# Window attention in float32 tiles instead of bfloat16 parts: a two-layer hybrid block on eight cores

## The chip, the cores and the metric

One Trainium2 chip, all eight cores (NeuronCores), each with its own 4 of the 32 images and a full copy of the weights. Nothing is exchanged between cores. The time is that of the slowest core, in microseconds (us).

## What is computed

The reference, cut to what matters here (x is 32 x 16 x 16 x 96, 12 heads of 8 channels, windows of 8 x 8 = 64 tokens):

```python
x = x + window_attention(groupnorm32(x))       # softmax(q k^T / sqrt(8)) v per window and head, then proj
t = tokens(x)                                  # 32 images of 256 tokens, 96 channels
t = t + linear_attention(layernorm(t))         # 512 groups of 16 in shape; k, v features, gauss mask, proj
t = t + moe(layernorm(t))                      # 4 experts 96 -> 384 -> 96, exact gelu, top 2 of 4 by softmax gate
```

The change touches the first line only: q, k and v of the window attention, its scores, the softmax and P times V. Softmax is taken with the row maximum subtracted, and q and k must keep float32 accuracy.

## The kernel before

The program is written out by hand: each engine has one in-order list of steps, one call per step with the image b (0 to 3) and, for attention, the pair of windows p (0, 1) as arguments; g = 2b + p counts the eight pairs. Semaphores order steps of different engines. Loops are only inside a step. So a step that waits holds all that stands behind it on its engine. The lists are at the end of each engine's block: PE from line 859, ACT from 1172, DVE from 1593, POOL (GpSimd) from 520, SP (SyncE, which issues all DMAs) from 385.

Front, for each image: `x_transpose` (PE, L582) to channels x tokens, `copy_xT` (ACT), `gn_stats_of`, `gmean`, `gn_spread_of`, `gvar`, `gn_var_of`, POOL's `gn_rstd_of`, and `gn_apply` (DVE, L1364) that writes the normalised image xh. `q_proj` and `k_proj` (PE, L597, L605) multiply by the 96 columns each of wqkv0; `v_proj` (L616) gives token-major values.

Then q and k are each cut into three bfloat16 parts, whose sum is the float32 number: ACT's `first_part` (L1060), DVE's `rest_of` (L1371), ACT's `second_part` (L1064), DVE's `third_part` (L1376). Six products of parts keep the accuracy of float32. To have them in one matmul, `spread` (SP, L356) stores the parts to DRAM, repeated by slot, and `pack` (L370) loads them back, so that q_packed and k_split hold 6 products x 8 channels x 2 = 96 rows for a pair of heads. POOL clears k_split (`clear_keys`, L417) so that each head meets only its own channels. `scores_of` (L652, matmuls L662) takes 12 bfloat16 matmuls for a pair of windows (96 rows, 64 tokens, 128 columns). `maxima` (DVE, L1384) reduces over PSUM, `max_parts` (L1393, L1395) cuts the maxima in two parts, `max_transpose` (PE, L673) turns them, and ACT's `pack_max` (L1095) writes them into 24 spare rows of q_packed; the keys have ones there (`pad_keys`, L1301). `shifted_scores` (L687) repeats the products transposed, keys as rows, with the maximum already subtracted, 24 matmuls; `exp_probs` (ACT, L1103); `pv` (L701) with the values as stationary operand (a column of ones gives the sums), output channel-major; `copy_o` (ACT, L1110), `oT1` (PE, L714) turns that to tokens, `normalise` (DVE, L1403), `oT2` (L721) turns it back, `y0` projects (L731). Behind it follows the linear attention: h1 (`h1_transpose`), `kv` (L744), `attn_sum`, `attn_times_proj`, `fold`, `y1`, h2 (`h2_transpose`), `gate` (L795) for the image.

Experts, from `up(0, 0)` (PE list, line 986): two tiles of two images, each with 12 chunks: `up` (L825, L834, L835), two gelus on ACT (L1168, L1169), `hidden_rest` (DVE, L1568), `down` (L845 to L847), `mix_expert` (L1579), `add_expert` (L1586). `up(0, 0)` waits for the weights of the experts, which POOL rounds and cuts in two parts (`round_weights`, `rest_weights`, L501, L510), and for the mixing shares of images 0 and 1. The tails of images 2 and 3 run between the chunks. The experts' four weight loads leave SP one by one behind the `pack` of each image.

PE's list holds 188 fillers (`keep_busy`, L624: identity times identity, 256 columns, result unused), called as `busy_until_scores`, `busy_until_shifted` and `busy_until_experts`.

## Time and profile before

| | us |
|---|---|
| runs: median (lowest to highest of 2) | 144.23 (143.85 to 144.61) |
| profiled execution, its own time | 142.44 |
| its span on the slowest core (core 2) | 140.4 |
| busy in the span: PE / DVE / ACT / POOL | 110.9 / 92.6 / 71.4 / 41.4 |
| spans of the eight cores | 135.0 to 140.4 |

How to read it: the span goes from the first to the last instruction of the core that took longest; the execution's own time has what lies around it too. Busy is the time in which an engine had an instruction under way. PEld is TensorE's load of the stationary operand, which overlaps with its matmuls. A matmul's own duration holds its way through the array, so for the cost of a row of matmuls one takes the distance from the first start to the start of what follows.

### The profile page before, as it was taken

Reading aid. Unit: us, or ns where it says so; the run is one execution under the profiler, and the core shown is the slowest. Engines: PE = TensorE matmul, PEld = TensorE weight load, DVE = VectorE, ACT = ScalarE, POOL = GpSimd, SP = SyncE. Lnnn points to the kernel's source line nnn. Section 1 sums busy time; section 2 is a strip of 40 time slices with the busy share of each in tenths; the row PEclk is TensorE's granted clock in tenths of the full one; section 3 lists DMA queues with packets and bytes.
Section 4 is the critical chain, followed back from the end, with each engine's and each line's share of the span. In section 5 each row is a group of like instructions: output and inputs, shape, how many; then the busy total and the mean of one; then the engine's idle time right before and its main releaser. Section 6 shows DMA issues by size and latency. Waiting matters only on the chain.

```text
span 140.4 us, 2945 instructions; the slowest of 8 cores (135.0 to 140.4 us)
## 1 busy us (share of the span) xinstructions
PE 110.9 (79%) x1089; PEld 79.1 (56%) x1089; DVE 92.6 (66%) x271; ACT 71.4 (51%) x140; POOL 41.4 (30%) x70
## 2 busy tenths in 40 slices
PE   1119988599269996999559999997889999499951
PEld 0115665467157763887457777864556565365631
DVE  1877858363233799485336847868667997796991
ACT  3104024037216536527701855199998979198800
POOL 7670291050004086028022371014303228000000
PEclk9999999959856998699977999999999999999999
DMA  3601339822781511222710000034000000053011
GB/s 41 171 23 49 98 63 229 227 69 91 174 274 36 162 59 47 69 59 89 185 67 0 5 0 7 0 112 114 0 5 0 0 0 0 0 138 91 2 56 56
DMA packets 7552, 10.07 MB, mean 72 GB/s; under 512 B 689, under 2 KB 5938, under 8 KB 7346
## 3 DMA queue, kind: packets, MB, share of 16 engines
q1 hardware_dynamic: 7538, 9.89, 26.6%
q8 instruction: 8, 0.13, 0.4%
q14 instruction: 6, 0.05, 0.1%
HBM read 7.12 MB, written 2.77 MB: 70 GB/s over the span
## 4 chain that ended last, share of the span: by engine, by line
PE 44%; DVE 20%; issue 13%; ACT 9%; DMA 5%; POOL 4%; POOLq 3%; DVEq 0%; ACTq 0%
PE ps L624 13%; DMA stage<-mix_dram 4%; PE ps L701 3%; PE ps L662 3%; ACT hidden L1168 3%; POOLq L62 3%; ACT hidden_part L1169 2%; PE ps L687 2%; PE ps L597 2%; DVE xh L1364 2%; POOL gn_rstd L474 1%; PE ps L616 1%; PE ps L714 1%; PE ps L731 1%; PE ps L834 1%
## 5 line engine op out<-in xcount | busy, mean ns | idle before, releaser
L624 PE MATMUL ps<-ident_b 128*128 128x256 bf16 x188 | 31.1, 304 | 0.0
L624 PEld LDWEIGHTS ps<-ident_b 128*128 128x128 bf16 x188 | 18.9, 109 | 4.8 <-issue 0.7
L1168 ACT ACTIVATE hidden<-ps,params 128x512 f32<-128x512 f32 x24 | 16.6, 691 | 4.5 <-PE ps L847 3.3
L1568 DVE TENSOR_TENSOR hidden_part<-hidden,hidden_part 128x512 fp32r<-128x512 f32 x24 | 16.1, 689 | 1.0 <-ACT hidden_part L1169 0.9
L1169 ACT ACTIVATE hidden_part<-ps,params 128x512 fp32r<-128x512 f32 x24 | 16.5, 689 | 0.0
L1384 DVE TENSOR_REDUCE neg_max<-ps 128x12 f32<-128x768 f32 x8 | 7.6, 955 | 11.0 <-PE ps L662 10.9
L662 PE MATMUL ps<-k_split,q_packed 96*64 96x128 bf16 x96 | 5.4, 263 | 8.7 <-issue 8.7
L1095 ACT ACTIVATE q_packed<-ps 24x768 bf16<-24x768 bf16 x8 | 6.4, 803 | 8.5 <-PE ps L673 8.4
L1060 ACT ACTIVATE parts<-ps 96x256 bf16<-96x256 f32 x8 | 3.0, 377 | 14.9 <-PE ps L597 13.6
L845 PE MATMUL ps<-hidden_part,down_part 128*96 128x512 f32 x24 | 10.1, 423 | 0.5 <-DVE hidden_part L1568 0.3
L834 PE MATMUL ps<-in_a,up_a 128*128 128x512 f32 x24 | 10.5, 439 | 0.0
L662 PEld LDWEIGHTS ps<-k_split,q_packed 96*64 96x64 bf16 x96 | 3.9, 134 | 10.6 <-issue 10.5
L846 PE MATMUL ps<-hidden_part,down_part 128*96 128x512 f32 x24 | 9.5, 394 | 0.0
L847 PE MATMUL ps<-hidden_part,down_part 128*96 128x512 f32 x24 | 9.5, 394 | 0.0
L835 PE MATMUL ps<-in_b,up_b 128*128 128x512 f32 x24 | 9.4, 393 | 0.0
L484 POOL TENSOR_TENSOR ln_rstd<-ln_var,minus_half 128x2 f32<-128x2 f32 x4 | 3.6, 906 | 18.6 <-DVE ln_var L1464 18.6
L1103 ACT ACTIVATE probs<-ps 128x768 f32<-128x768 f32 x8 | 6.4, 806 | 3.2 <-PE ps L687 3.2
L479 POOL TENSOR_TENSOR ln_rstd<-ln_var,minus_half 128x2 f32<-128x2 f32 x4 | 2.8, 710 | 16.7 <-DVE ln_var L1421 16.7
L474 POOL TENSOR_TENSOR gn_rstd<-gn_var,minus_half 96x1 f32<-96x1 f32 x4 | 3.0, 745 | 14.8 <-DVE gn_var L1360 14.8
L597 PE MATMUL ps<-xh,wqkv 97*96 97x256 f32 x8 | 3.4, 515 | 3.5 <-DVE xh L1364 3.5
L701 PE MATMUL ps<-probs,v_heads 128*32 128x64 f32 x192 | 6.0, 245 | 0.0
L1138 ACT ACTIVATE attn_proj<-ps 96x96 f32<-96x96 f32 x4 | 1.0, 245 | 9.9 <-PE ps L764 9.9
(171 smaller groups left out, 250.3 us busy)
## 6 DMA issues: line engine op xcount, KB each, us to landing
stage<-mix_dram SPq DMA_DIRECT2D x2, 768.0 KB, 5.1
parts_dram<-parts SPq DMA_DIRECT2D x8, 144.0 KB, 3.8
q_packed<-parts_dram SPq DMA_DIRECT2D x8, 144.0 KB
k_split<-parts_dram SPq DMA_DIRECT2D x8, 144.0 KB
parts_dram<-parts SPq DMA_DIRECT2D x8, 96.0 KB, 3.8
stage<-w_a SPq DMA_DIRECT2D x1, 768.0 KB, 9.1
stage<-w_b SPq DMA_DIRECT2D x1, 768.0 KB, 8.4
stage<-w_down SPq DMA_DIRECT2D x1, 576.0 KB, 7.2
```

Source lines behind the costliest of these rows:

```text
L624: pe.matmul(ps[:, bank, 0:FILL], ident_b[:, :], ident_b[:, :].unsqueeze(1).broadcast_to([128, FILL // 128, 128]), start=True, stop=True)
L662: last = pe.matmul(s_ps[w2 * T:(w2 + 1) * T, hp // 3, 2 * (hp % 3):2 * (hp % 3) + 2, :], q_packed[b % 2][0:KROWS, hp, at:at + T], k_split[ ...
L701: last = pe.matmul(o_ps[third * VW:(third + 1) * VW, r * N + w * T:r * N + (w + 1) * T], v_heads[b % 2][:, w, hp, :], probs[g % 2][:, hp, ...
L834: pe.matmul(up_bank(t, n), up_a[:, e, cols], in_a[t][:, :], start=False, stop=False)
L835: pe.matmul(up_bank(t, n), up_b[:, e, cols], in_b[t][:, :], start=False, stop=True).then_inc(up_ready, 1)
L845: pe.matmul(down_ps[e % 2], w[0], h[0][:, :], start=c == 0, stop=False)
L846: pe.matmul(down_ps[e % 2], w[1], h[0][:, :], start=False, stop=False)
L847: pe.matmul(down_ps[e % 2], w[0], h[1][:, :], start=False, stop=c == CH - 1).then_inc(down_done, 1)
L1168: act.activation(hidden[n % 4][:, :], up_bank(t, n), ACT.Gelu, bias=bias).then_inc(hidden_ready, 1)
L1169: act.activation(hidden_parts[n % 4][0][:, :], up_bank(t, n), ACT.Gelu, bias=bias)\
L1384: dve.tensor_reduce(neg_max[g % 2][:, :].rearrange("p (b h) -> p b h", b=2), s_ps, AX.X, ALU.max, negate=True).then_inc(neg_max_ready, 1)
L1568: dve.tensor_tensor(hidden_parts[n % 4][1][:, :], hidden[n % 4][:, :], hidden_parts[n % 4][0][:, :].bitcast(F32), ALU.subtract).then_inc(h ...
```

## The change

- q and k are projected to 128 rows each: two sides of 64 (6 heads each), with 8 rows ahead and 8 behind the 48 channels. The weights of these rows are set by DVE (`set_pads`); rows 2 to 7 of q are 0 and those of k are 1.
- k is laid out as k_heads: 6 copies per side, each with one head's rows and its row of ones, the rest 0. For images 0 and 1 DVE makes them by a mask (`mask_keys`, with `head_mask`'s columns); for images 2 and 3 ACT copies k to SBUF and SP moves the rows over the old ones by 12 DMAs an image (`place_keys`).
- Scores: 4 float32 matmuls on 64x64 tiles of the array per pair of windows. The maxima are turned in float32 (a 128x128 transpose) into rows 2 to 7 of both sides, and DVE adds them to q there (`shift_queries`); `shifted_scores` keeps 24 matmuls, now float32 on 64x64 tiles.
- P times V: P is the stationary operand, the result has tokens as rows; `copy_o` and `oT1` go, `normalise` reads PSUM.
- The bfloat16 parts, their way through DRAM, `max_parts`, `pack_max`, `clear_keys`, `select_heads` and `pad_keys` go.
- The four expert loads leave right behind the first loads; POOL's weight steps start earlier in its list.
- Fillers: 188 become 36 (3, 7, 4, 1 up to image 2, 1 and 3 behind max_transpose(3, 1), 16 and 1 ahead of the experts). All lists are rearranged. In PE's: k_proj(2), y0(0), max_transpose(1, 1), v_proj(2), shifted_scores(1, 1), x_transpose(3), scores_of(2, 0); and k_proj(3), oT2(1), attn_times_proj(0), scores_of(2, 1), shifted_scores(2, 0), fold(0), scores_of(3, 0). Behind the start of the experts, `h2_transpose(3)` and `gate(3)` stand one chunk of `up` earlier (before up(0, 9), and before up(0, 11) instead of behind it), ACT's steps for them before gelu(0, 9) where they stood up to gelu(0, 11), and DVE does add_expert, mix_expert and hidden_rest in another order; the steps themselves are the same.

```diff
...
-            def spread(b):
...
-            def pack(b, s):
...
+            def place_keys(b):
+
+                sp.wait_ge(k_copied, b - 1)
+                sp.wait_ge(shifted_ready, NP * (b - 1))
+                for g in range(2):
+                    for j in range(HG):
+                        rows = slice(g * SIDE + HD + j, g * SIDE + HD + HG * HD, HG)
+                        load(k_heads[b % 2][rows, j, :], k_sb[b % 2][rows, :], k_placed[b])
 
             load(x_in[:, 0, :, :], x[:, 0, :, :], x_loaded[0])
-            load(wqkv0[:, :], w_first, first_loaded)
+            load(wqkv0[:, 0:2 * QR].rearrange("p (g r) -> p g r", g=4)[:, :, HD:HD + HG * HD],
+                 w_first[:, 0:2 * C].rearrange("p (g r) -> p g r", g=4), first_loaded)
+            load(wqkv0[:, 2 * QR:2 * QR + C], w_first[:, 2 * C:3 * C], values_loaded)
...
-            for b in range(NB):
-                spread(b)
-                pack(b, 0)
-                pack(b, 1)
-                load(*experts[b], experts_loaded[b])
+            for i in range(4):
+                load(*experts[i], experts_loaded[i])
+            place_keys(2)
...
             def k_proj(b):
                 pe.wait_ge(xh_ready, b + 1)
                 if b >= 2:
-                    pe.wait_ge(q_rest, b + 1)
+                    pe.wait_ge(q_copied, b + 1)
                 elif b:
-                    pe.wait_ge(k_rest, b)
-                pe.matmul(qk_ps[b][1], wqkv0[:, C:2 * C], xh[b][:, :], start=True, stop=True).then_inc(k_ready, 1)
+                    pe.wait_ge(k_masked, NP)
+                else:
+                    pe.wait_ge(first_loaded, 16)
+                    pe.wait_ge(pads_set, 4)
+                pe.wait_ge(ones_set, b + 1)
+                pe.matmul(k_ps[b], wqkv0[:, QR:2 * QR], xh[b][:, :], start=True, stop=True).then_inc(k_ready, 1)
 
...
             def scores_of(b, p):
 
                 g = NP * b + p
-                if p == 0:
-                    pe.wait_ge(packed_loaded[b][0], 32)
-                    pe.wait_ge(packed_loaded[b][1], 32)
+                if b < 2:
+                    pe.wait_ge(k_masked, g + 1)
+                elif p == 0:
+                    pe.wait_ge(k_placed[b], 16 * NH)
+                pe.wait_ge(q_copied, b + 1)
                 pe.wait_ge(neg_max_ready, g)
-                for hp in range(HP):
-                    for w2 in range(2):
-                        at = (2 * p + w2) * T
-                        last = pe.matmul(s_ps[w2 * T:(w2 + 1) * T, hp // 3, 2 * (hp % 3):2 * (hp % 3) + 2, :],
-                                         q_packed[b % 2][0:KROWS, hp, at:at + T],
-                                         k_split[b % 2][0:KROWS, :, hp, at:at + T], start=True, stop=True)
+                for w2 in range(2):
+                    tokens = slice((2 * p + w2) * T, (2 * p + w2 + 1) * T)
+                    for side in range(2):
+                        rows = slice(side * SIDE, (side + 1) * SIDE)
+                        last = pe.matmul(s_ps[w2 * T:(w2 + 1) * T, side, :, :], q_sb[b][rows, tokens],
+                                         k_heads[b % 2][rows, :, tokens], start=True, stop=True)
                 last.then_inc(scores_ready, 1)
 
             def max_transpose(b, p):
                 g = NP * b + p
-                pe.wait_ge(max_part2, g + 1)
-                pe.wait_ge(max_packed, g)
-                if g == 0:
-                    pe.wait_ge(ident_ready, 1)
-                pe.transpose(max_ps, neg_max_parts[g % 2][:, :], ident_b[:, :]).then_inc(max_ready, 1)
+                pe.wait_ge(neg_max_ready, g + 1)
+                pe.wait_ge(probs_ready, g)
+                pe.transpose(max_ps, neg_max[g % 2][:, :], ident[:, :]).then_inc(max_ready, 1)
 
             def shifted_scores(b, p):
 
                 g = NP * b + p
-                pe.wait_ge(max_packed, g + 1)
-                pe.wait_ge(probs_ready, g)
-                if p == 0 and b < 2:
-                    pe.wait_ge(kpad_set, b + 1)
-                for hp in range(HP):
-                    for w2 in range(2):
-                        tokens = slice((2 * p + w2) * T, (2 * p + w2 + 1) * T)
-                        at = (hp % 3) * TP + w2 * T
+                pe.wait_ge(q_shifted, g + 1)
+                for w2 in range(2):
+                    tokens = slice((2 * p + w2) * T, (2 * p + w2 + 1) * T)
+                    for i in range(HG // 2):
                         for odd in range(2):
-                            last = pe.matmul(pT_ps[odd * T:(odd + 1) * T, hp // 3, at:at + T],
-                                             k_split[b % 2][:, odd, hp, tokens], q_packed[b % 2][:, hp, tokens],
-                                             start=True, stop=True)
+                            for side in range(2):
+                                rows = slice(side * SIDE, (side + 1) * SIDE)
+                                last = pe.matmul(pT_ps[odd * T:(odd + 1) * T, side, i * TP + w2 * T:i * TP + (w2 + 1) * T],
+                                                 k_heads[b % 2][rows, 2 * i + odd, tokens],
+                                                 q_shift[g % 2][rows, w2 * T:(w2 + 1) * T], start=True, stop=True)
                 last.then_inc(shifted_ready, 1)
 
             def pv(b, p):
+
                 g = NP * b + p
                 pe.wait_ge(probs_ready, g + 1)
                 pe.wait_ge(v_copied, b + 1)
-                pe.wait_ge(o_copied, b)
-                for w2 in range(2):
-                    w = 2 * p + w2
-                    for hp in range(HP):
-                        third, r = hp % 3, hp // 3
-                        last = pe.matmul(o_ps[third * VW:(third + 1) * VW, r * N + w * T:r * N + (w + 1) * T],
-                                         v_heads[b % 2][:, w, hp, :], probs[g % 2][:, hp, w2 * T:(w2 + 1) * T],
+                if b and p == 0:
+                    pe.wait_ge(o_norm_ready, b)
+                for hp in range(HP):
+                    for w2 in range(2):
+                        at = p * NH + 4 * (hp % 3) + hp // 3
+                        last = pe.matmul(o_ps[w2 * T:(w2 + 1) * T, at:at + 3:2, :],
+                                         probs[g % 2][:, hp, w2 * T:(w2 + 1) * T], v_heads[b % 2][:, 2 * p + w2, hp, :],
                                          start=True, stop=True)
                 last.then_inc(pv_done, 1)
 
...
-            def oT1(b):
-                pe.wait_ge(o_copied, b + 1)
+            def oT2(b):
...
+            def copy_q(b):
+                act.wait_ge(q_ready, b + 1)
+                act.activation(q_sb[b][:, :], q_ps, ACT.Copy).then_inc(q_copied, 1)
+
+            def copy_k(b):
+                act.wait_ge(k_ready, b + 1)
+                act.activation(k_sb[b % 2][:, :], k_ps[b], ACT.Copy).then_inc(k_copied, 1)
-            def pack_max(b, p):
...
-            def copy_o(b):
...
+            def set_pads():
+
+                pads = wqkv0[:, 0:2 * QR].rearrange("p (g r) -> p g r", g=4)
+                dve.memset(pads[:, :, SIDE - HD:SIDE], 0.0).then_inc(pads_set, 1)
+                dve.memset(pads[:, 0:2, 0:HD], 0.0).then_inc(pads_set, 1)
+                dve.memset(pads[0:C, 2:4, 0:HD], 0.0).then_inc(pads_set, 1)
+                dve.memset(pads[C:C + 1, 2:4, 0:HD], 1.0).then_inc(pads_set, 1)
+
+            def head_mask():
+
+                dve.wait_ge(pool_const, 4)
+                own = ident[:, :].rearrange("p (s r) -> p s r", s=2)[:, :, 2:2 + (HD + 1) * HG]\
+                    .rearrange("p s (d j) -> p j s d", j=HG)
+                dve.tensor_reduce(head_rows_of[:, :], own, AX.XY, ALU.add).then_inc(head_rows_ready, 1)
...
+            def mask_keys(b, p):
+
+                dve.wait_ge(k_ready, b + 1)
+                if b == 0 and p == 0:
+                    dve.wait_ge(head_rows_ready, 1)
+                cols = slice(p * TP, (p + 1) * TP)
+                dve.tensor_tensor(k_heads[b][:, :, cols], k_ps[b][:, cols].unsqueeze(1).broadcast_to([QR, HG, TP]),
+                                  head_rows_of[:, :].unsqueeze(2).broadcast_to([QR, HG, TP]), ALU.mult)\
+                    .then_inc(k_masked, 1)
 
             def maxima(b, p):
                 g = NP * b + p
                 dve.wait_ge(scores_ready, g + 1)
                 if g >= 2:
-                    dve.wait_ge(max_part2, g - 1)
-                dve.tensor_reduce(neg_max[g % 2][:, :].rearrange("p (b h) -> p b h", b=2), s_ps, AX.X, ALU.max,
-                                  negate=True).then_inc(neg_max_ready, 1)
-
-            def max_parts(b, p):
+                    dve.wait_ge(max_ready, g - 1)
+                else:
+                    dve.wait_ge(max_cleared, g + 1)
+                dve.tensor_reduce(neg_max[g % 2][:, :].rearrange("p (b h) -> p b h", b=2)[:, :, 2:2 + HG], s_ps, AX.X,
+                                  ALU.max, negate=True).then_inc(neg_max_ready, 1)
+
+            def shift_queries(b, p):
+
                 g = NP * b + p
-                own_max, own_parts = neg_max[g % 2], neg_max_parts[g % 2]
-                dve.wait_ge(neg_max_ready, g + 1)
+                dve.wait_ge(max_ready, g + 1)
                 if g >= 2:
-                    dve.wait_ge(max_ready, g - 1)
-                dve.tensor_copy(own_parts[:, 0:NH], own_max[:, :]).then_inc(max_part1, 1)
-                dve.wait_ge(max_part1, g + 1)
-                dve.tensor_tensor(own_parts[:, NH:2 * NH], own_max[:, :], own_parts[:, 0:NH], ALU.subtract)\
-                    .then_inc(max_part2, 1)
+                    dve.wait_ge(shifted_ready, g - 1)
+                dve.tensor_tensor(q_shift[g % 2][:, :], q_sb[b][:, p * TP:(p + 1) * TP], max_ps, ALU.add)\
+                    .then_inc(q_shifted, 1)
...
             def normalise(b):
 
-                dve.wait_ge(oT1_ready, b + 1)
-                dve.reciprocal(o_rden[b][:, :], oT1_ps[:, :, HD]).then_inc(o_rden_ready, 1)
+                dve.wait_ge(pv_done, NP * (b + 1))
+                dve.reciprocal(o_rden[b][:, :], o_ps[:, :, HD]).then_inc(o_rden_ready, 1)
                 dve.wait_ge(o_rden_ready, b + 1)
-                dve.tensor_tensor(o_norm[b][:, :, :], oT1_ps[:, :, 0:HD],
+                dve.tensor_tensor(o_norm[b][:, :, :], o_ps[:, :, 0:HD],
                                   o_rden[b][:, :].unsqueeze(2).broadcast_to([128, NP * NH, HD]), ALU.mult)\
                     .then_inc(o_norm_ready, 1)
```

## Rows read from the trace of the kernel before

**Rows 1.** The chain that ended last: start us, us, what

```profile
8.43 2.13 DVE xh L1364
10.61 1.18 PE ps L597 x2
...
36.13 3.68 issue
...
66.63 0.68 PE ps L744 x4
...
68.86 2.77 issue
...
91.75 1.28 ACT L1168
...
106.65 0.23 PE ps L834
```

**Rows 2.** Stretches: length; busy us of PE, PEld, DVE, ACT, POOL; PEclk; DMA share; GB/s

```profile
0.00:8.40 8.40, 1.59 (x6) 1.02 (x6) 3.94 (x14) 1.66 (x2) 5.61 (x16) 1.00 0.45 93
8.40:91.50 83.10, 69.45 (x886) 51.96 (x886) 51.31 (x166) 33.17 (x75) 26.25 (x49) 0.90 0.33 88
91.50:140.40 48.90, 39.85 (x197) 26.09 (x197) 37.33 (x92) 36.56 (x64) 9.56 (x6) 1.00 0.15 41
...
39.80:43.50 3.70, 3.69 (x46) 2.92 (x47) 1.30 (x3) 1.73 (x5) 1.19 (x3) 0.50 0.61 187
```

**Rows 3.** Costliest groups, shapes apart: busy us, mean ns | idle before

```profile
L624 PE MATMUL ps<-ident_b 128*128 128x256 bf16 x188 | 31.1, 304 | 0.0
...
L1384 DVE TENSOR_REDUCE neg_max<-ps 128x12 f32<-128x768 f32 x8 | 7.6, 955 | 11.0 <-PE ps L662 10.9
...
L1371 DVE TENSOR_TENSOR rest<-ps,parts 96x256 f32<-96x256 f32 x8 | 3.3, 415 | 3.0 <-ACT parts L1060 3.0
...
L1376 DVE TENSOR_TENSOR parts<-rest,parts 96x256 bf16<-96x256 f32 x8 | 3.2, 415 | 0.5 <-ACT parts L1064 0.5
...
L1395 DVE TENSOR_TENSOR neg_max_parts<-neg_max,neg_max_parts 128x12 bf16<-128x12 f32 x8 | 2.4, 294 | 0.3
...
L1393 DVE CAST neg_max_parts<-neg_max 128x12 bf16<-128x12 f32 x8 | 2.1, 266 | 0.2
```

**Rows 4.** SyncE's issues in order of time, and one landing time

```profile
12.22 0.35 SPq L362 DMA_DIRECT2D parts_dram<-parts  x1
...
16.75 1.57 SPq L354 DMA_DIRECT2D q_packed<-parts_dram  x2
...
mix_dram<-mixT SPq DMA_DIRECT2D x2, 8.0 KB, 1.3
```

**Rows 5.** TensorE's matmuls in order of time: start us, us, what

```profile
60.95 0.67 PE L616 MATMUL ps<-wqkv,xh 97*64 97x48 f32 x16
61.55 0.69 PE L731 MATMUL ps<-params,oT_sb 97*128 97x96 f32 x4
62.17 0.57 PE L687 MATMUL ps<-q_packed,k_split 120*64 120x64 bf16 x24
62.67 1.27 PE L624 MATMUL ps<-ident_b 128*128 128x256 bf16 x10
63.87 0.65 PE L701 MATMUL ps<-probs,v_heads 128*32 128x64 f32 x24
64.44 0.39 PE L624 MATMUL ps<-ident_b 128*128 128x256 bf16 x2
...
91.57 0.50 PE L825 MATMUL ps<-in_c,up_c 32*128 32x512 f32 x4
92.01 0.50 PE L834 MATMUL ps<-in_a,up_a 128*128 128x512 f32 x1
```

**Rows 6.** VectorE in order of time, beside GpSimd's weight rests

```profile
52.28 0.92 DVE L1393 CAST neg_max_parts<-neg_max 128x12 bf16<-128x12 f32 x1
```

**Rows 7.** ScalarE in order of time, in the second half of the experts

```profile
122.92 0.69 ACT L1168 ACTIVATE hidden<-ps,params 128x512 f32<-128x512 f32 x1 [2.91 <-PE ps L847]
```

More of the change, by code:

```diff
@@ L710, in oT1 @@
                 else:
[L711 to L719 removed]
+                    pe.wait_ge(k_masked, 2 * NP)
                 for p in range(NP):
@@ L861, in _ @@
             gvar(0)
+            k_proj(0)
             q_proj(0)
-            k_proj(0)
+            filler_there()
+            busy_until_shifted(0, 3)
+            scores_of(0, 0)
+            v_proj(0)
             x_transpose(1)
-            busy_until_scores(0, 6)
+            max_transpose(0, 0)
+            scores_of(0, 1)
+            shifted_scores(0, 0)
             gmean(1)
-            busy_until_scores(0, 5)
+            busy_until_scores(2, 7)
             gvar(1)
-            busy_until_scores(0, 11)
+            max_transpose(0, 1)
@@ L870, in _ @@
+            pv(0, 0)
+            shifted_scores(0, 1)
+            k_proj(1)
             q_proj(1)
-            k_proj(1)
-            v_proj(0)
-            busy_until_scores(0, 1)
+            busy_until_shifted(2, 4)
             x_transpose(2)
-            busy_until_scores(0, 19)
+            scores_of(1, 0)
             gmean(2)
-            busy_until_scores(0, 6)
-            scores_of(0, 0)
+            v_proj(1)
+            pv(0, 1)
+            max_transpose(1, 0)
             gvar(2)
-            v_proj(1)
@@ L892, in _ @@
[L892 to L905 removed]
             y0(0)
             max_transpose(1, 1)
[L908 to L909 removed]
+            v_proj(2)
@@ L923, in _ @@
-            max_transpose(2, 0)
-            busy_until_shifted(4, 5)
-            attn_sum(0)
-            oT1(1)
-            busy_until_shifted(4, 2)
-            attn_times_proj(0)
+            attn_sum(0)
+            max_transpose(2, 0)
+            k_proj(3)
+            oT2(1)
+            attn_times_proj(0)
+            scores_of(2, 1)
+            shifted_scores(2, 0)
+            fold(0)
+            scores_of(3, 0)
             max_transpose(2, 1)
-            busy_until_shifted(4, 4)
@@ L931, in _ @@
-            fold(0)
-            oT2(1)
-            busy_until_shifted(4, 3)
             y1(0)
-            v_proj(3)
             y0(1)
-            shifted_scores(2, 0)
-            busy_until_scores(6, 10)
             pv(2, 0)
-            busy_until_scores(6, 3)
+            shifted_scores(2, 1)
+            scores_of(3, 1)
+            max_transpose(3, 0)
             h2_transpose(0)
             h1_transpose(1)
-            shifted_scores(2, 1)
-            busy_until_scores(6, 3)
+            shifted_scores(3, 0)
@@ new lines, in _ @@
+            gn_stats_of(1)
+            square_offsets()
+            ones_values(0)
+            ones_rows(2)
+            sum_lam()
+            maxima(0, 1)
+            gn_spread_of(1)
+            keep_lam()
+            gn_var_of(1)
+            shift_queries(0, 1)
+            ones_rows_tail(0)
+            ones_rows(3)
+            ones_values(1)
+            gn_apply(1)
+            mask_keys(1, 0)
+            mask_keys(1, 1)
+            gn_stats_of(2)
+            maxima(1, 0)
+            gn_spread_of(2)
@@ L1665, in _ @@
             norm1(1)
+            shift_queries(3, 0)
+            maxima(3, 1)
             rest_in_b(0)
```

572 lines of the change are left out of this document (198 added, 374 removed).

## The prediction, made before the changed kernel ran

> **What bounds the kernel now.** I read the stretches first, then the chain, the groups, and the instructions in order of time around the groups that change. The profiled execution took 142.44 us, of which 140.4 us are span; 2.0 us lie around it. The span splits at 91.5 us, where the experts' first matmuls start, just ahead of the first gelu's table load (91.75) [rows 1]. Behind the cut (48.9 us) the experts run: ACT 36.6 us and PE 39.9 us busy [rows 2], ACT doing two gelus per chunk. Ahead of it lies the attention of four images. There DVE is busy 51.3 of 83.1 us, ACT 33.2, PE 69.5 [rows 2]. PE's share is false: 188 matmuls of L624 are fillers on the identity, 31.1 us together [rows 3], so real work is some 38 us. No engine bounds the front; it waits for the way of q and k through DRAM. The chain shows it twice as "issue" just ahead of L662 (scores): 3.68 us from 36.13 and 2.77 us from 68.86 [rows 1]. SP spends 1.57 us on issuing one pair of packing transfers [rows 4]. The idle has a second price: behind the first of these gaps the granted clock is 0.50, the lower level of 1.2 GHz, for 3.7 us [rows 2]. So the change attacks what bounds the first 91.5 us, but pays with PE work of a kind this trace has in pieces only.
>
> **The PE work that replaces it.** First the pitch of a pass (an instruction in float32 has two records, each a weight load and a stream). The stream: L744 has 192 columns, four records in 0.68 us [rows 1], 0.17 us for one, 0.89 ns a column. The load: L616 loads 64 columns 16 times in 0.60 us, 37 ns each, and its streams of 48 columns are about as long; L701 loads 32 columns 24 times in 0.57 us, 24 ns each, though each stream of 64 columns alone would take 57 ns, so it overlaps over its three column groups by more than two [rows 5]. Row groups overlap too: the four L825 (32 rows, 512 columns) are through in 0.44 us [rows 5], against 0.23 us for a single stream of such length, L834 at 106.65 [rows 1]; four in turn would need 0.9.
> - Scores: 12 bfloat16 instructions of 128 columns become 4 in float32 of 384 columns, on four 64x64 tiles. Eight passes of 0.34 us: 2.72 us in turn, 0.68 us all at once. I take 1.36, two at a time, as L701 and L825 show that factor or slightly more. Before: about 0.53.
> - Shifted scores: 24 instructions as before (0.50 us for 24 records, L687 [rows 5]), but float32, so 48 records of 64 loaded and 64 streamed columns. At the pitch of L687 (21 ns) 1.0 us; streams in turn 48 x 57 ns = 2.7 us; nothing overlapped (37 + 57 ns) 4.5 us. I take 30 ns, between L701 and L616: 1.44 us.
> - P times V: 24 records of 64 loaded and 18 streamed columns; 24 to 37 ns, 0.57 to 0.9 us; taken 0.74 (before 0.57). The oT1 transposes (0.6 us an image) and ACT's copy of o go.
> The trace shows 37 ns for 64 float32 columns loaded. The Trainium skill ("TensorE: Matmul & The Clock Gate", section on LDWEIGHTS) puts a load at its columns divided by 1.2, 53 ns here; the trace disagrees at L616, and by the rule the shifted scores alone would take 2.56 us and the sum would come out 9 us later.
>
> **PE's queue of the front, summed** (us, full clock; for work that stays as it is, the distance from its start to the next one's in the order of time, as L731's 0.62 for y0 [rows 5]). Per image: input transposes 0.37, group mean and variance 0.66, q and k 1.3, v 0.60, scores 2 x 1.36, maxima transposes 0.46, shifted 2 x 1.44, PV 2 x 0.74, oT2 0.27, y0 0.55 (two of four calls lie near 0.5), h1 0.3: 11.6, for four images less the last h1 46.2. The tails of images 0 and 1 and half of 2 (kv 0.68, attention sum, projection, fold, y1, h2, gate) 8.2; constants 0.5; the 36 fillers left, at 0.11 us, 4.0. Together 58.9 us. (The same list with the old durations gives 42 where the windows leave 38, so it is not too short.)
> - Start: the normalised image 0 is applied from 8.43 for 2.13 us [rows 1], while POOL clears v and keys; DVE's time for 96x256 elements is otherwise some 0.42 (L1371) [rows 3]. POOL's next step is now a weight rounding that waits for its load, so xh is there at about 8.9, less 0.5 since DVE no longer copies the identity first: 8.4 instead of 10.6.
> - Low clock at the start: q and k of image 0 take 1.18 us for a pair of passes of 256 columns that 0.89 ns a column would make 0.46 [rows 1]; for the first real microseconds I add 2.
> - Placing keys: images 2 and 3 no longer mask on DVE; after ACT's copy of k, SP issues 12 transfers of 8 KB each. An issue takes 0.35 us (L362) [rows 4], 12 take 4.2; an 8 KB store lands in 1.3 us [rows 4]; with the copy about 6 us from k's matmul to the scores. In PE's queue v, the maxima transpose, the shifted scores of (1,1), an input transpose and y0 stand between k_proj(2) and scores_of(2,0), some 3 us; between k_proj(3) and scores_of(3,0) 3.5 us. PE waits 3 + 2.5 = 5.5 us. What queues behind: gmean(3), h1 and pv(1,0), hence all of DVE.
> - The gate's chain before the experts (softmax, rank, shares, on DVE) after gate(1): 16 fillers cover most; 2 us more.
> The experts start at 8.4 + 58.9 + 2 + 5.5 + 2 = 76.8 us, 14.7 earlier than 91.5.
>
> **DVE, ACT, POOL.** DVE loses rests and third parts (3.3 + 3.2) and the maxima's parts (2.1 + 2.4) [rows 3], 11.0 us. It gains four key masks of 128x768 from PSUM, as L1384 0.955 us [rows 3], 3.8; eight query shifts of 128x128 from PSUM, some 0.3 each, 2.4; pads 0.7: minus 4. That leaves about 51 of the 55 us of both front windows, in 76.8: near PE, not over it. POOL's weight work now runs earlier and beside it, and it can hold DVE: the 12-element cast L1393 at 52.28 took 0.92 us, where its eight average 0.266 [rows 3, 6]. I count that in the range (up to 4 us). ACT loses 15 us and gains 2: never late. The four expert loads leave at once, so POOL's last weight rest, long before 76 us, hides; without that cover the experts would wait for it.
>
> **Behind the cut** the same work runs. The last gate of the pair of images comes about two gelus earlier in ACT's order, which works on a stall: ACT waits 2.91 us at 122.92 because DVE stands in the second gate's softmax [rows 7]. The waits are not removed, only shifted; I take 1 us (bounds -3 and +2, reordering can lose as well).
>
> **Sum.** 142.4 - 14.7 - 1.0 = 126.7 us for an execution like the profiled one. The runs shown have a median of 144.23, 1.8 more; on their scale 128.5 us.
>
> **Rivals.**
> - A, all four tiles at once. For it: L825, with four row groups through in the time of two streams, and L701. Against: L616, with two column halves, gains nothing. Scores 0.8, shifted 1.0, PV 0.57: 8 x (0.56 + 0.44 + 0.17) = 9.4 us less, of which DVE, now the bound, takes 3 back: 122.1 us. The Trainium skill ("TensorEngine Tiling (Array Packing)", "Key Properties") says that different tiles load and multiply in parallel, which is this rival.
> - B, the other side: the 64x64 float32 tiles stream in turn, and PE becomes the bound of the front. For it: L616. Place: scores and shifted scores, four images of two pairs. Price: 8 x (1.36 + 1.3 + 0.2) = 22.9 us, less 3 of waits that the longer queue swallows: 148.4 us. It decides from 2.4 us a pair above my values (at 2.0 in total the time is that of before). With unhidden loads too it would pass 155.
> - C, waits for waits: an issue of the key transfers costs as much as a packing one (0.78, half of 1.57 [rows 4]), each placing takes 11 us, both in front of the scores, and PE falls to 1.2 GHz behind each as it does at 39.8 [rows 2]. 10.4 + 3.6 = 14 us: 142.5 us. Against: the rows are 1 KB and few.
>
> **How the numbers follow.** Forecast 0.45 (own range 124 to 134: overlap 1.0 to 1.9 us for scores, DVE held or not, the bounds behind the cut), A 0.25, B 0.14, C 0.16. A measurement tells about 2% (2.9 us) from no change. Faster by over 2%: forecast, A, and the cheaper third of C, 0.75; within 2%: the rest of C and the light end of B, 0.13; slower 0.12. The range, 118 to 144, leaves out B and the far end of A.
>
> **What would show it.** Right: the first gelu near 77 us; scores_of in 1.2 to 1.6 us and shifted_scores in 1.3 to 1.6 from their first start to PE's next; two stalls of PE ahead of the scores of images 2 and 3, ended by DMA; the first xh near 8.4; DVE at 65% or more of the front; the part behind the first gelu 47 to 49 us. Wrong: pair times above 2.5 us for either group (B), placing above 8 us or a clock of 0.5 behind it (C), or a front under 70 us with pair times under 1 us (A).

## The result and the profile after

The changed kernel takes 152.41 us (median of 11 runs, 150.4 to 153.52) where the kernel before takes 143.69 us beside it (10 runs): a ratio of 1.060, 95% interval 1.053 to 1.066. It is slower. Forecast were 128.5 us and a range of 118 to 144. Some executions show a lower granted clock on the cores of one die; from the experiments on, a kernel's time is therefore the median of its executions without that, except for x2_mask_all, which had none and whose median is over all six. The profiled execution took 150.62 us, span 148.9 us on core 0. From its page, the busy time of the engines and, in 40 slices, the share of PE, the granted clock and the DMA engines:

```profile
PE 112.5 (76%) x1081; PEld 78.8 (53%) x1081; DVE 82.4 (55%) x254; ACT 60.1 (40%) x118; POOL 32.8 (22%) x67
PE   0379749999905999139989878685988799898851
PEclk9999995555555555955699999999569999999998
DMA  1079910000000000000000000080000000080011
```

DVE and ACT lost what they should have (before: [rows 2]), and the DMA engines are all but idle after the loads (two slices excepted). What stands out is the clock line: 5, the lower level of 1.2 GHz, for ten slices on end, and two holes in PE's row. The windows of core 0, to be read against [rows 2] (the columns are the same: length, busy time of each engine, granted clock, DMA share), first the three parts, then the stretch ahead of the first hole:

```profile
0.00:8.40 8.40, 1.72 (x7) 1.15 (x7) 2.84 (x16) 1.66 (x2) 4.99 (x24) 1.00 0.11 24
8.40:94.30 85.90, 67.73 (x880) 49.11 (x880) 42.07 (x147) 22.63 (x54) 20.84 (x37) 0.72 0.13 39
94.30:148.90 54.60, 43.05 (x195) 28.51 (x195) 37.52 (x93) 35.84 (x63) 7.02 (x6) 0.93 0.14 37
23.00:40.00 17.00, 17.00 (x198) 12.16 (x197) 8.33 (x24) 4.39 (x12) 3.01 (x6) 0.50 0.01 4
```

The experts start at 94.3 us (forecast 76.8, before 91.5), and the part behind is 54.6 us (forecast 47.9, before 48.9): 17.5 and 6.7 us late. PE is busy 67.7 us in the front though it has 152 fillers less than before. The column of the clock shows 1.00 up to 20 us, but PE's own durations say that it ran at half pace until about 14 us (the first two rows of the tiles below).

The holes are the placings of the keys. The chain of waits over the first one (start, duration, what), twelve issues of SP's queue of which the first two and the last stand here:

```profile
35.77 0.87 PE ps L563 x2
36.66 0.39 ACT k_sb L982
37.07 0.72 SPq L337
37.84 0.63 SPq L337
...
43.82 0.62 SPq L337
44.48 1.69 DMA k_heads<-k_sb
46.21 1.56 PE ps L626 x8
```

From the end of k's projection to the scores it takes 9.6 us: copy 0.39, twelve issues 7.4, landing 1.7. The list of what PE waited for (total, times, longest) names them first:

```profile
PE ps L626 <- DMA k_heads<-k_sb: 11.2, 2, 5.7
PE ps L563 <- DVE xh L1253: 3.6, 2, 2.2
```

Core 0's 11.2 us are the least of the eight: the other seven wait 13.3 to 14.8 us for the keys. Behind the first of the two waits, from 46.3 to 50 us, the clock is 0.50 on all eight.

On core 0 the clock first falls at 22 us, behind the other wait of that list (L563, 2.2 us). The chain shows what PE waited for there (start, duration, what): POOL took the roundings of w_b, which wait for their load, ahead of image 1's gn_rstd.

```profile
8.53 10.40 DMA stage<-w_b
18.98 1.86 POOL up_b L454 x4
20.85 0.53 POOL gn_rstd L427
21.40 1.07 DVE xh L1253
```

That this order of POOL's is the cause is not shown. On cores 1, 2, 3 and 7 the clock is down by 21 us already, ahead of this wait, and core 5 waits 1.99 us at the same place and stays at 1.00.

And the tiles, on which the prediction turned. PE in order of time, first at half pace, then across the rise to full clock (scores_of at 14.24), then at full clock, and last at 0.50; the cost is the distance to the next start:

```profile
10.92 1.56 PE L626 MATMUL ps<-k_heads,q_sb 64*64 64x384 f32 x8
12.41 1.09 PE L577 MATMUL ps<-wqkv,xh 97*64 97x48 f32 x16
...
14.24 1.24 PE L626 MATMUL ps<-k_heads,q_sb 64*64 64x384 f32 x8
15.30 0.87 PE L646 MATMUL ps<-q_shift,k_heads 64*64 64x64 f32 x48
16.10 0.33 PE L539 MATMUL ps<-gn_mv,group_mean 96*96 96x1 f32 x2
...
18.58 0.88 PE L661 MATMUL ps<-v_heads,probs 128*64 128x18 f32 x24
19.39 0.81 PE L646 MATMUL ps<-q_shift,k_heads 64*64 64x64 f32 x40
...
31.86 1.52 PE L646 MATMUL ps<-q_shift,k_heads 64*64 64x64 f32 x48
33.31 0.66 PE L673 MATMUL ps<-ident,o_norm 128*96 128x128 f32 x2
```

The shifted scores take 0.80 us (15.30 to 16.10), P times V 0.81 (18.58 to 19.39), and at 0.50 the shifted scores take 1.45. Scores take 1.49 at half pace (10.92 to 12.41); at full clock they stand below in a row of x8_both_orders: 0.69. So the 64x64 float32 tiles overlap about fourfold (eight passes that would take 2.72 us in turn); rival B is refuted by the trace alone, and rival A's prices are right in their sum, 2.31 us a pair against 2.37, though P times V costs 0.81 and not 0.57.

### The profile page after: what moved, and what is told of

It is laid out like the page before. It is cut to its first block, busy times and chain, and to the rows that moved or that the text cites. A ratio compares the mean times of both kernels' runs of the same rounds, so it can differ in the third digit from the quotient of the medians.

```text
span 148.9 us, 2856 instructions; the slowest of 8 cores (145.0 to 148.9 us)
## 1 busy us (share of the span) xinstructions
PE 112.5 (76%) x1081; PEld 78.8 (53%) x1081; DVE 82.4 (55%) x254; ACT 60.1 (40%) x118; POOL 32.8 (22%) x67
## 4 chain that ended last, share of the span: by engine, by line
PE 40%; SPq 14%; issue 13%; DVE 11%; DMA 9%; ACT 8%; POOL 3%; DVEq 0%; ACTq 0%; POOLq 0%
SPq L337 14%; DMA stage<-w_b 7%; PE ps L626 5%; PE ps L661 4%; ACT hidden L1071 3%; PE ps L786 2%; DMA k_heads<-k_sb 2%; PE ps L797 2%; PE ps L696 2%; PE ps L787 2%; PE ps L563 2%; PE ps L551 2%; PE ps L646 2%; ACT hidden_part L1072 2%; PE ps L799 2%
## 5 line engine op out<-in xcount | busy, mean ns | idle before, releaser
L626 PE MATMUL ps<-k_heads,q_sb 64*64 64x384 f32 x64 | 11.9, 837 | 11.2 <-DMA k_heads<-k_sb 11.2
L786 PE MATMUL ps<-in_a,up_a 128*128 128x512 f32 x24 | 11.3, 470 | 0.0
L646 PEld LDWEIGHTS ps<-q_shift,k_heads 64*64 64x64 f32 x384 | 8.9, 177 | 2.8 <-DVE q_shift L1282 1.4
L646 PE MATMUL ps<-q_shift,k_heads 64*64 64x64 f32 x384 | 9.7, 266 | 0.0
L661 PEld LDWEIGHTS ps<-v_heads,probs 128*64 128x64 f32 x192 | 8.6, 181 | 1.6 <-issue 1.5
L626 PEld LDWEIGHTS ps<-k_heads,q_sb 64*64 64x64 f32 x64 | 2.5, 204 | 13.1 <-DMA k_heads<-k_sb 11.8
L661 PE MATMUL ps<-v_heads,probs 128*64 128x18 f32 x192 | 9.4, 243 | 0.0
L563 PE MATMUL ps<-xh,wqkv 97*128 97x256 f32 x8 | 4.6, 673 | 3.6 <-DVE xh L1253 3.6
L585 PE MATMUL ps<-ident_b 128*128 128x256 bf16 x36 | 6.2, 306 | 1.0 <-DVE neg_max L1273 1.0
L786 PEld LDWEIGHTS ps<-in_a,up_a 128*128 128x128 f32 x24 | 4.9, 206 | 2.3 <-issue 1.5
## 6 DMA issues: line engine op xcount, KB each, us to landing
stage<-w_b SPq DMA_DIRECT2D x1, 768.0 KB, 10.4
```

The source lines that it names most:

```text
L626: last = pe.matmul(s_ps[w2 * T:(w2 + 1) * T, side, :, :], q_sb[b][rows, tokens], k_heads[b % 2][rows, :, tokens], start=True, stop=True)
L646: last = pe.matmul(pT_ps[odd * T:(odd + 1) * T, side, i * TP + w2 * T:i * TP + (w2 + 1) * T], k_heads[b % 2][rows, 2 * i + odd, tokens], q ...
L661: last = pe.matmul(o_ps[w2 * T:(w2 + 1) * T, at:at + 3:2, :], probs[g % 2][:, hp, w2 * T:(w2 + 1) * T], v_heads[b % 2][:, 2 * p + w2, hp, ...
L786: pe.matmul(up_bank(t, n), up_a[:, e, cols], in_a[t][:, :], start=False, stop=False)
```

## The experiments

The kernel before ran beside each group on the same chip: 144.4 us beside x1 to x4, 143.0 beside x5 to x8, 143.0 beside x9 to x12 and 142.8 beside x13 and x14. So a difference between kernels of the first group and of a later one can be off by 1.4 us. The question: what are the two holes, the low clock and the two orders each worth?

**Filling the holes, removing them, and both.** x1 adds fillers in PE's queue:

```diff
+            busy_until_scores(2, 22)
             k_proj(1)
+            busy_until_scores(4, 40)
             scores_of(2, 0)
+            busy_until_scores(6, 40)
             scores_of(3, 0)
```

> The kernel after with 102 fillers more in PE's queue, in the three places where it stood idle: 22 ahead of k_proj(1), 40 ahead of scores_of(2, 0), 40 ahead of scores_of(3, 0). The waits are not touched. Theory K (the granted clock costs the most: PE falls to 0.50 behind its idle gaps and its real work of the front, 17 us from 23 and 13 us from 46, runs at half speed): clock 1.00 through the front, scores groups 0.70 us instead of 1.5, 12 to 15 us less, about 139. Rival W (the two waits for the placed keys cost the most, the clock is a side effect that other waits would fill): the waits last longer by what PE gains ahead of them, within 3 us of the kernel after, 150 to 155. Rival N (the 64x64 float32 work lowers the clock by itself, gap or not): clock 0.50 in the stretches of scores and shifted scores as before, no gain, plus up to 3 us for the fillers.

Measured: 146.55 us (146.55 to 148.82 in all four runs), 5.9 less than the kernel after. Neither: the clock theory wanted 12 to 15, the other at most 3. On core 7 PE in order of time shows why (the bracket is idle time and its releaser):

```profile
34.77 4.53 PE L585 MATMUL ps<-ident_b 128*128 128x256 bf16 x40
42.15 1.56 PE L626 MATMUL ps<-k_heads,q_sb 64*64 64x384 f32 x8 [2.85 <-DMA k_heads<-k_sb]
```

The clock has been at full speed from 20 us to here, PE reaches the hole at 34.8 instead of 40.8, and the hole is 7.4 us long instead of 5.4. What the clock gives ahead of a wait, the wait takes back in part; and the clock fell behind it all the same.

x2 computes the same, but masks the keys of images 2 and 3 on DVE as those of 0 and 1 (place_keys, copy_k and their waits go):

```diff
-            place_keys(2)
-            place_keys(3)
...
+            mask_keys(2, 0)
+            mask_keys(2, 1)
             shift_queries(1, 1)
...
             shift_queries(2, 0)
+            mask_keys(3, 0)
+            mask_keys(3, 1)
```

> The kernel after with the keys of images 2 and 3 masked by DVE out of PSUM like those of images 0 and 1; ACT's copy of k and the 24 key transfers are gone. DVE has four masks of 0.95 us more (3.8 us). Rival W: PE's two stalls of 5.4 and 5.7 us go, DVE takes some 2 back: 9 us less, about 143. Theory K: the gap at 20 to 22.5 stays, and so does the clock of 0.50 behind it; the stalls go, but the clock has nothing that lifts it, so the front gains 11 and gives back up to 6: 145 to 149, clock 0.50 from 22 on for 30 us or more.

Measured: 132.91 us (130.23 to 136.07), 19.5 less than the kernel after, twice what theory W expected. The clock came back with them: 0.90 to 0.99 by core, against 0.81 to 0.88. Below are the windows of core 2, front and experts' part. They show a front at a granted clock of 1.00. Core 2 is one of the fastest; the slowest, core 3, has 0.85 in its front and starts the first gelu at 78.9 us instead of 72.4:

```profile
8.40:71.15 62.75, 52.48 (x880) 37.58 (x881) 45.30 (x151) 21.90 (x52) 20.88 (x37) 1.00 0.15 50
71.15:122.80 51.65, 40.30 (x195) 26.19 (x195) 37.50 (x93) 35.70 (x63) 7.02 (x6) 0.98 0.13 39
```

Against core 0 of the kernel after, core 2's front is 23.1 us shorter: 15.2 us of PE busy time (the same 880 instructions, 67.7 against 52.5) and 7.9 us of idle time. Theory K's expectation, a clock of 0.50 for 30 us since nothing lifts it, fell.

x3 is x2 with 32 fillers more (22, 6 and 4 at the three places).

> Both: keys of all four images masked by DVE, and 32 fillers (22 ahead of k_proj(1), 6 ahead of scores_of(2, 0), 4 ahead of scores_of(3, 0)). Theory K and W together: no stall of over 2 us and clock 1.00 through the front, the experts start 20 us earlier than in the kernel after (about 75), 131 to 135. If rival N holds, clock 0.50 in the stretches of the scores all the same, and about 143.

Measured: 134.44 us (134.44 to 142.66 in all four runs), no gain over x2: with the holes gone, further fillers there are not needed.

**The kernel before with few fillers.** x4 cuts the calls of busy_until_* from 188 fillers to 36.

> The kernel before with 36 fillers instead of 188 (22 ahead of the first scores, 14 ahead of the first mixing transpose), so as many as the kernel after has. Theory K: the change takes the clock away with the fillers; here too it falls to 0.50 behind the waits for q and k, 4 to 10 us more than before, 148 to 154. Rival W: the fillers only fill waits, their absence costs under 2 us, 143 to 146.

Measured: 146.72 us, ratio 1.017 (1.009 to 1.024), between the two theories' ranges. The front's clock falls from 0.90 to 0.65 [rows 2], and yet the experts start only some 5 us later (96.45 against 91.5). The likely reason, not tested, is that the slower work fills time in which PE would wait for the transfers through DRAM:

```profile
8.40:97.00 88.60, 66.80 (x739) 49.54 (x740) 52.44 (x169) 34.32 (x76) 26.24 (x50) 0.65 0.31 82
```

**Half of the issues on another queue.** x5 is the kernel after, where ACT issues the six transfers of one side behind copy_k:

```diff
-                for g in range(2):
+                for g in range(1):
...
+            def place_half(b):
+                act.wait_ge(k_copied, b - 1)
+                act.wait_ge(shifted_ready, NP * (b - 1))
+                for j in range(HG):
+                    rows = slice(SIDE + HD + j, SIDE + HD + HG * HD, HG)
+                    act.dma_start(k_heads[b % 2][rows, j, :], k_sb[b % 2][rows, :]).then_inc(k_placed[b], 16)
```

> The kernel after, with 6 of the 12 key transfers of each placing issued from ACT's queue instead of SP's. Theory I (the stalls are the time of 12 issues of 0.65 us in one queue): the last issue is out 3.9 us earlier, PE's two stalls fall from 5.6 to about 2 us each, 7 to 9 us less, more if the shorter idle keeps the clock up: 142 to 146. Rival L (the stalls end with the landing of 12 transfers that take turns, whoever issues them): no gain, 150 to 153.

Measured: 145.10 us (143.01 to 146.16 in all four runs), 7.3 less: the issue theory. The chain over the second placing (five of the six issues of ACT's queue lie on it; first and last shown):

```profile
53.37 0.39 ACT k_sb L982
53.79 0.63 ACTq L989
...
57.13 0.63 ACTq L989
57.79 1.84 DMA k_heads<-k_sb
59.67 1.56 PE ps L626 x8
```

6.3 us from copy to scores instead of 9.6, with a landing as before. The wait for keys is no longer in PE's list; in its place stands 3.7 us for v's copy, which queues behind the issues on ACT. The Trainium skill ("DMA: Bandwidth & Descriptors", "Rules for kernel authors") says that spreading transfers over issuing engines only saves issue time; this run agrees, as the landing did not get shorter (1.84 against 1.69 us).

**The two orders.** x6 is x2 with the instruction orders behind the first gelu copied from the kernel before, on PE, ACT and DVE (58, 36 and 59 calls, the same ones). x7 is x2 with one call moved on POOL, and x8 is both:

```diff
             clear_values(1)
+            gn_rstd_of(1)
             round_weights(1, 0)
             round_weights(1, 1)
             round_weights(1, 2)
             round_weights(1, 3)
-            gn_rstd_of(1)
```

> x2_mask_all with the orders behind the first gelu as the kernel before has them (PE from up(0, 2) on, ACT from gelu(0, 0), DVE from hidden_rest(0, 0)). Theory O (the new order of the experts' part costs time by itself): first gelu to end 47.5 to 48.5 us instead of 50.4 to 51.9, so 2.5 to 4 us less, 129 to 130.5. Rival E (the part is longer because the experts start before their inputs of images 2 and 3 are made, whatever the order): unchanged, 132 to 134.

> x2_mask_all with POOL's gn_rstd(1) ahead of the four roundings of up_b, which wait for their weights' landing. If POOL's order is what starts the low clock: the idle of PE at 20 to 22.5 shrinks by 1 to 2 us and the clock stays at 1.00 there on the slower cores too, 3 to 5 us less, 128 to 130. If image 1's variance itself comes that late: within 1 us of x2_mask_all.

> Both of these: the sum of the two gains if both theories hold, about 126; about 129 if only the experts' order counts.

Measured: 129.46, 131.59 and 125.65 us. Over all its runs x2 has 130.23 to 136.07 us, x6 128.39 to 131.40, x7 129.74 to 132.55 and x8 125.41 to 128.68 (127.0 is its median over all four, the figure that the expectations below count from). The times alone part only x8 from x2. For x6 the traces decide: from the first gelu to the end, x2's eight cores take 50.4 to 51.9 us and x6's 48.5 to 49.7, so the order theory stands, at some 3 us. x7's gain of 1.3 us is not clear of the scatter, and at a front clock of 1.00 x2 starts its first gelu at 72.2 us and x8, with the POOL order, at 72.0: what that order is worth stays open. x8 is the version that beats both kernels: ratio 0.881 to the kernel before (0.871 to 0.890). The windows of its core 3, and PE in order of time there:

```profile
8.40:70.75 62.35, 52.15 (x881) 37.64 (x882) 44.56 (x151) 22.02 (x52) 20.89 (x37) 1.00 0.17 51
70.75:119.10 48.35, 39.34 (x195) 26.16 (x195) 37.23 (x92) 35.16 (x63) 10.81 (x6) 0.98 0.15 42
```

```profile
14.47 0.88 PE L621 MATMUL ps<-k_heads,q_sb 64*64 64x384 f32 x8
15.16 0.88 PE L641 MATMUL ps<-q_shift,k_heads 64*64 64x64 f32 x48
```

The part behind the cut is 48.35 us with the old order here, 51.65 with the new one on x2's core 2, both at a clock of 0.98.

**What bounds the front then, and what the placing costs alone.** Four kernels around x8. x9 issues the scores twice (`for w2 in (0, 1, 0, 1)`). x12 puts each mask of DVE into a spare buffer first and then does it again. x11 drops all 36 fillers. x10 is the kernel after with both orders of x8, keys placed by DMA.

> x8_both_orders with every scores_of issued twice (the second pass writes the same values): 8 x 0.70 us of PE more. If the four 64x64 tiles overlap and PE's queue is what bounds the front, as the prediction said: 8 x 0.70 = 5.6 us more, 132 to 133.5. If they streamed in turn (rival B): 8 x 2.7 = 22 us more. If DVE's chain bounds the front and PE has slack: under 3 us more, 127 to 130.

> x8_both_orders with each of the eight key masks of DVE preceded by the same operation into a spare buffer: 8 x 0.95 us of DVE more. If DVE's chain bounds the front: 5 to 8 us more, 132 to 135. If PE's queue does: under 3 us more. If both do in turn (what either has more is felt by a half): 3 to 5 us for this one and for x9_scores_twice.

Measured: x9 128.90 us, 3.3 more for 5.6 us of PE: PE has some slack, but not for all of it. At a front clock of 0.97 its first gelu starts at 74.7 to 75.5 us on four cores, on x8's five at 72.2 to 72.8. x12 137.13 us, 11.5 more for 7.6 us of DVE. Its front clock is only 0.80 to 0.84; at 0.84 the first gelu starts at 84.0 to 84.6 us, where x2's core 3 has 78.9 at 0.85, so between 5 and 6 us are the masks and the rest goes with the lower clock. I took the 11.5 for DVE's throughput; the third reading of the expectation, both engines felt in turn, fits the two runs about as well.

> x8_both_orders without its 36 fillers. If the fillers hold the clock up: 0.50 ahead of the experts and behind 20 us, 2 to 5 us more, 129 to 132. If PE's own work holds it and the fillers only stand in the queue: 0 to 3 us less, 124 to 127.

Measured: 136.08 us, 10.4 more. I had 2 to 5. Its front on core 1 has a clock of 0.72, where x8 has 0.90 to 1.00 with the same work:

```profile
8.40:81.42 73.02, 64.14 (x844) 47.02 (x845) 44.81 (x150) 21.53 (x52) 20.83 (x37) 0.72 0.15 43
```

> The kernel after, keys placed by DMA as there, with the two orders of x8_both_orders (experts' part as in the kernel before, gn_rstd(1) ahead of the roundings of up_b). Theory P (the placing alone costs what it cost between the kernel after and x2_mask_all, 19.5 us, whatever the rest): 127.0 + 19.5 = 146.5, 145 to 148. Rival (the low clock that begins at 22 us was half of it, and the POOL order takes that away): 139 to 143.

Measured: 145.47 us. Against x8 (125.65) the placing costs 19.8 us with everything else equal (the kernel before took 143.0 us beside both), near the 19.5 between the kernel after and x2, so the price doesn't hang on the two orders. PE waits for the keys 13.9 to 15.0 us by core, much as on seven cores of the kernel after (core 2, the slowest):

```profile
PE ps L626 <- DMA k_heads<-k_sb: 15.0, 2, 8.0
```

**The split between wait and clock.** x13 is x10 with 22, 65 and 65 fillers at the places of x1, enough to cover the holes.

> x10_after_orders (145.5 us, keys placed by DMA) with 152 fillers more where PE stands idle: 22 ahead of k_proj(1), 65 (some 7.2 us at full clock) ahead of scores_of(2, 0) and as many ahead of scores_of(3, 0). The waits stay. Theory CW (of the 23 us between the start of the experts in the kernel after and in x2_mask_all, 15 are real PE work at 0.50, 8 are idle time; the second is the wait itself, the first follows from it and can be had back): clock 0.95 and more in the front, 6 to 10 us less, 136 to 139. Rival: what the clock gives the fillers take, or the clock falls at other places: 143 to 147.

Measured: 139.98 us (139.49 to 144.83 in all four runs), 5.5 less, just short of the first expectation's 6 to 10. Core 6 kept the full clock through the whole front; windows, and PE around the first placing:

```profile
8.40:84.72 76.32, 68.58 (x1032) 52.24 (x1033) 41.34 (x147) 22.54 (x54) 20.86 (x37) 1.00 0.14 43
```

```profile
31.43 0.67 PE L563 MATMUL ps<-xh,wqkv 97*128 97x256 f32 x2
...
34.56 7.26 PE L585 MATMUL ps<-ident_b 128*128 128x256 bf16 x65
42.81 0.88 PE L626 MATMUL ps<-k_heads,q_sb 64*64 64x384 f32 x8 [0.99 <-DMA k_heads<-k_sb]
```

At full clock the experts start at 84.7 us, 14.0 later than on x8's core 3 at the same clock. PE has no real work from 34.6 to 42.8 (8.2 us), and at the second placing from 51.2 to 58.4 (7.2 us, fillers to the end). From k_proj to the scores it takes 6.9 and 6.6 us longer than on x8's core 3; the 22 fillers ahead of k_proj(1) hold it 1.5 us more at first, most of which is gone again by the experts. So of the 19.8 us some 14 are the wait itself, and the rest, 5 to 6, goes with the clock. The windows of x2 (15.2 busy at the lower clock, 7.9 idle) had misled me: at 1.2 GHz the slower work fills a part of the same wait.

**Taking work from DVE.** x14 is x8 with images 2 and 3 masked by ACT, six copies with the head's column as scale.

> x8_both_orders (127.0 us) with the keys of images 2 and 3 masked by ACT (six copies of 128x256 with the head's column as scale, some 0.4 us each) instead of by DVE (2 x 0.95 us an image). If DVE's chain bounds the front (x12: 7.6 us more of it cost 10.3): 3.8 us less of DVE give 2 to 4 us, 123 to 125. If the 2.3 us of ACT an image stand between k and the scores as a new wait: 127 to 130.

Measured: 130.18 us, 4.5 more, not 2 to 4 less. DVE's busy time in the front is 41.6 instead of 44.6 us on core 3, and it helped nothing. The masks of image 2 in x8 (DVE) and in x14 (ACT), both on core 3:

```profile
30.66 1.82 DVE L1257 TENSOR_TENSOR k_heads<-ps,head_rows_of 128x768 f32<-128x768 f32 x2 [1.12 <-PE ps L561]
```

```profile
30.99 2.27 ACT L984 ACTIVATE k_heads<-ps,head_rows_of 128x256 f32<-128x256 f32 x6
```

They end at 33.3 instead of 32.5 us, and PE waits 1.8 us for them ahead of v, where x8 waits 1.25. Behind that wait the clock falls, on core 3 to 0.53 from 35.4 to 38 us (x8: 1.00), and the next scores take 1.49 us (35.68 to 37.17) instead of 0.70. So a part of the 4.5 us is the clock. At a front clock of 0.92 x14's first gelu starts at 75.3 to 76.2 us on three cores and x8's at 73.9 on core 0; by that the masks on ACT cost 1.4 to 2.3 us and the lower clock the rest. Work taken from DVE gained nothing at a like clock either, which speaks against x12 as DVE's throughput. What fits x12, x14 and the placing alike is that the way from k's projection to the scores is on the path, whoever does it: DMA (some 10.5 us an image), ACT (2.3) or DVE (1.8). That it is the only such way was not tried, and at a like clock x12 paid only 5 to 6 of the 7.6 us that it put there.

## Why the prediction was wrong

- **Start and tiles.** Image 0's q and k start at 8.3 us as forecast (8.4). The tile terms were too large: 1.36, 1.44 and 0.74 us a pair were taken, 0.70, 0.80 and 0.81 measured, so 8 x (0.66 + 0.64 - 0.07) = 9.8 us too much, in the direction of rival A. The rows from which A was argued (four row groups through in the time of two streams, [rows 5]) pointed the right way, and the one against it (L616) did not. The Trainium skill ("TensorEngine Tiling (Array Packing)", "Key Properties") has different tiles load and multiply in parallel; the trace agrees, eight passes in 0.70 us against 2.72 in turn. The prediction also set 37 ns a load at L616 against the 53 ns of the rule that the Trainium skill ("TensorE: Matmul & The Clock Gate", section on LDWEIGHTS) has, and called that a disagreement. L616's loads alternate between two column halves, so 37 ns a load can be 75 ns a half, and the row says nothing against the rule.
- **"PE's queue of the front, summed".** The sum took the front as bounded by PE's queue. With the tiles' true sizes it is 49.1 us; without the placing, at full clock, x2's core 2 needs 62.75 us from 8.4 to the experts, 52.5 of them busy. So PE stood idle some 10 us for the chains between the engines (k to masks, maxima to shifted queries, norms), and those the sum had left out but for two terms. The two errors cancelled: 76.8 less the 5.5 of the placing is 71.3, and x2 measured 71.15. x9 shows the slack.
- **"Placing keys", the step that failed.** Priced at 3 + 2.5 = 5.5 us, measured 19.8 (x10 against x8). An issue was taken at 0.35 us by L362; it costs 0.62 to 0.66, near the 0.78 of the packing row, both of which stood in [rows 4]. From the copy to the scores it then is 9.6 us on core 0 of the kernel after and 10.5 on x13's core 6, not 6. The cover was taken as 3 and 3.5 us; on x13's core 6 PE does real work for 2.6 and 2.5 us after k's projection. Then the clock, 5 to 6 us, for which the step had no term; it is 0.50 behind the first placing on all eight cores of the kernel after. This is rival C's mechanism with about rival C's price: it gave each placing 11 us and 14 us more than the forecast; the runs show 14.3 more. (That the time is still 10 us above C's 142.5 has the causes below.) The sentence against C ("the rows are 1 KB and few") named no duration, and was false: the issue costs per transfer.
- **"Low clock at the start", 2 us, and 36 fillers left.** PE runs at half pace from 8.3 to about 14 us, which costs about 3 us by these rows (an estimate: half of that stretch). That taking away 152 fillers bares the clock later on was no term. x11 prices the 36 that remain at 10.4 us in x8, and x4 shows 2.3 us for removing 152 in the kernel before. In the kernel after the clock is 0.72 to 0.82 in the front, by core.
- **"Behind the cut", 1 us less.** It became longer: 54.6 us instead of 48.9 in the profiled execution. The new order alone costs some 3 us at the same clock (51.65 against 48.35, and x2 against x6 on all cores), the rest goes with the clock of 0.93. POOL's earlier weight work had up to 4 us of the range, for a cast that it could hold; that it stands ahead of gn_rstd(1) and waits there for a load was not seen (its price is open, see x7).
- **DVE, ACT, POOL.** DVE is busy 44.9 us up to the experts (2.84 + 42.07; forecast 51), 49% of the front instead of the 65% or more that I named as a sign: it waits behind PE's holes. The sum's 51 had also left out that pad_keys' copies (1.9 us) go and that two casts at the start (1.40 and 1.35 us before) now take 0.2 each. The sign of rival A, a front under 70 us, was not seen either, though its pair times were there; the placing hid it.

The two terms above were luck: tiles too dear by 9.8 us and some 10 us of idle time left out cancelled, and hid each other until x2 and x9.

The sum anew, on the scale of the medians: 128.5 less 5.5 of placing is 123.0, x8 measures 125.7 (+2.7, tiles and chains and clock net); placing 19.8 gives x10's 145.5; the two orders, x10 against the kernel after, 6.9 give 152.4.

## What to carry to other kernels

Price a transfer that the path waits for by its count of issues times the issue of the nearest row in kind, up to its landing, and set against it only the work that PE truly has behind the producer; here four masks of 0.95 us beat 24 transfers by 19.8 us. Placing the keys by fewer and larger transfers was not tried. Ask of every wait on PE what the clock does behind it, and of every filler removed which wait it stood in; but a wait with a fixed end takes back what a higher clock gains ahead of it. When a sum of one engine's queue comes out right, look at its idle time before believing it.

## What was not expected of the hardware

- The clock does not always come back by work alone: on core 0 of the kernel after PE had an instruction under way for 17.00 of 17.00 us at 0.50 (23 to 40 us). The Trainium skill ("TensorE: Matmul & The Clock Gate", Part 1) lets a busy array return to 2.4 GHz; over these 17 us of core 0 the trace disagrees. On cores 1, 2, 3 and 7 of the same execution it agrees: there too the clock was 0.50 from 22 to 24 us, and the same list of instructions ran at 1.00 from 30 to 34. What makes the difference was not found.
- The same program differs by core in when the clock falls: on core 6 of the kernel after it is 1.00 from 20 to 38 us and falls only in the first hole (0.84 in 34 to 40, 0.50 in 40 to 50), on core 0 at 22 us.
- A short wait can be enough for a fall, but its length alone does not decide: in x14 PE stood idle for 1.82 us ahead of image 2's v and the clock fell behind it on all eight cores, in x8 for 1.25 us at the same place and it fell on none; yet core 5 of the kernel after stood idle for 1.99 us at 22 us and kept 1.00.
- A transfer of 8 KB within SBUF costs 0.62 us of the issuing queue on SP (single ones up to 1.29 us, x13) and 0.63 to 1.12 on ACT (x5), and 1.7 to 1.8 us to land.
